# A flat opening with routing first, a third staging buffer, and one-hots in column pairs

**Profiler page.** The page is one execution under the profiler, slowest core; times in us unless marked ns, Lnnn a source line. Parts: engine busy times, 40 slices in busy tenths (PEclk is TensorE's granted clock), DMA queues, the critical chain, the costliest instruction groups (busy, mean ns, idle before and its releaser), DMA issues.

```text
span 715.1 us, 19902 instructions
## 1 busy us (share of the span) xinstructions
PE 690.4 (97%) x6436; PEld 599.0 (84%) x6437; DVE 372.8 (52%) x728; ACT 397.2 (56%) x823; POOL 211.6 (30%) x313
## 2 busy tenths in 40 slices
PE   7999999989987899999999999999999999999997
PEld 6777777779876788888888888888888888888886
DVE  6788887668999543323332332333233222237666
ACT  4777767577764464554554454455455445555442
POOL 3000000010000535445444444554545344121110
PEclk9999999999999999999999999999999999999999
DMA  8467765484455533223222222322332223248765
GB/s 270 149 228 234 251 216 202 167 269 133 153 180 176 160 86 77 77 66 81 73 70 80 77 74 73 81 73 66 81 80 68 61 54 76 79 126 300 223 203 175
DMA packets 75303, 95.96 MB, mean 134 GB/s; under 512 B 43936, under 2 KB 52256, under 8 KB 75136
## 3 DMA queue, kind: packets, MB, share of 16 engines
q1 hardware_dynamic: 62784, 55.57, 26.0%
q0 software_dynamic: 12480, 39.86, 17.7%
HBM read 57.91 MB, written 28.18 MB: 120 GB/s over the span
## 4 chain that ended last, share of the span: by engine, by line
PE 80%; DVE 10%; DMA 4%; ACT 3%; issue 2%; SPq 0%; POOL 0%; DVEq 0%; POOLq 0%; ACTq 0%
PE bank L1441 33%; PE bank L1406 31%; DMA weight_stage<-in_wts 3%; PE bank L1417 3%; PE bank L1294 2%; DVE expert_weights L774 2%; PE bank L1335 2%; PE bank L1312 2%; PE bank L1286 2%; ACT expert_weights L557 1%; PE bank L1274 1%; PE bank L1324 1%; PE bank L1280 1%; PE bank L1356 1%; PE bank L1266 1%
## 5 line engine op out<-in xcount | busy, mean ns | idle before, releaser
L1441 PE MATMUL bank<-expert_weights,hidden_parts 128*128 (+1 forms) x2472 | 278.9, 273 | 1.6 <-DVE hidden_parts L1065 1.5
L684 ACT ACTIVATE hidden<-bank,b_columns 128x256 f32<-128x256 f32 x384 | 160.4, 472 | 204.8 <-PE bank L1406 201.9
L1406 PE MATMUL bank<-tile_rows_T,expert_weights 128*128 128x256 f16 x2304 | 262.5, 274 | 5.9 <-DMA tile_rows_T<-tile_rows 3.1
L1441 PEld LDWEIGHTS bank<-expert_weights,hidden_parts 128*128 128x128 f16 x2472 | 240.6, 98 | 31.7 <-DVE hidden_parts L1065 1.8
L1406 PEld LDWEIGHTS bank<-tile_rows_T,expert_weights 128*128 (+1 forms) x2304 | 226.2, 98 | 34.0 <-issue 6.7
L1065 DVE SCALAR_TENSOR_TENSOR hidden_parts<-hidden,hidden_parts 128x512 f16<-128x512 f32 x192 | 127.4, 690 | 167.2 <-ACT hidden_parts L689 167.1
L689 ACT ACTIVATE hidden_parts<-hidden 128x512 f16<-128x512 f32 x192 | 115.8, 632 | 0.0
L495 POOL DMA_INDIRECT expert_out_scratch<-y_rows,scatter_rows x64 | 72.5, 1133 | 53.7 <-POOL scatter_rows L491 53.7
L479 POOL DMA_INDIRECT tile_rows<-rows_scratch,gather_rows x64 | 66.7, 1043 | 38.6 <-POOL gather_rows L474 27.0
L1087 DVE SCALAR_TENSOR_TENSOR y_rows<-bank,b_rows 128x512 f32<-128x512 f32 x32 | 22.1, 692 | 84.4 <-PE bank L1441 81.9
L557 ACT ACTIVATE expert_weights<-weight_stage 128x1024 f32 (+1 forms) x38 | 39.8, 1056 | 26.9 <-DMA weight_stage<-in_wts 17.1
(11 more groups left out here) (178 smaller groups left out, 513.7 us busy)
## 6 DMA issues: line engine op xcount, KB each, us to landing
weight_stage<-in_wts POOLq DMA_DIRECT2D x20, 512.0 KB, 5.1
weight_stage<-in_wts SPq DMA_DIRECT2D x16, 512.0 KB, 4.3
expert_weights<-in_x SPq DMA_DIRECT2D x15, 512.0 KB, 5.3
rows_scratch<-normed_parts SPq DMA_DIRECT2D x8, 512.0 KB, 2.9
rows_T_scratch<-normed_T SPq DMA_DIRECT2D x8, 512.0 KB, 6.3
base_scratch<-expert_weights SPq DMA_DIRECT2D x8, 512.0 KB, 4.5
tile_rows_T<-rows_T_scratch SPq DMA_DIRECT2D x16, 256.0 KB, 4.0
weight_stage<-base_scratch SPq DMA_DIRECT2D x16, 256.0 KB, 3.7
```

The source lines that it names most:

```text
L684: ins = A(hb[:, k, i * TILE:(i + 1) * TILE], bank[UP_B[k]][:, i * TILE:(i + 1) * TILE], ACT.Silu, bias=b1s[:, ds(eb + (2 * k + i), 1)], sc ...
L1406: ins = mm(bank[UP_B[k]][:, i * TILE:(i + 1) * TILE], Wt[:, ds(e4 + c, 1), a, col:col + P].rearrange("p a n -> p (a n)"), xt[:, q, 2 * m + ...
L1441: ins = mm(bank[Y_B[q]][:, h * C:(h + 1) * C], hs[:, q, a, i, h * P:(h + 1) * P], Wt[:, ds(e4 + (2 + i // 4), 1), m, i % 4 * C:(i % 4 + 1) ...
```

**Starting point.**

- time, median of 3: 718.84 us (716.58 to 720.08)
- profiled execution: 716.79 us, span 715.1 us
- TensorE busy: 690.4 us, 97% of the span
- VectorE / ScalarE / GpSimd busy: 372.8 / 397.2 / 211.6 us
- chain that ended last, TensorE's share: 80%
- load of a weight chunk, issue to landing: 5.1 us (GpSimd's queue), 4.3 us (SyncE's queue)

**Task.**

```python
xn = layernorm(x)                       # x: 8 x 512 rows of 256
q, k, v = split(xn @ W_qkv.T);  q, k = relu(q) + eps, relu(k) + eps
attn = (q @ (k.T @ v)) / (q @ sum(k) + eps) @ W_out.T + b_out
gates = softmax(relu(xn @ Wr1 + br1) @ Wr2 + br2)        # 8 experts
tg, ti = top_k(gates, 2);  tg = softmax(tg / 2)
ffn = silu(xn @ Ws1 + bs1) @ Ws2 + bs2                   # shared expert, inner 1024
for e in range(8):
    ffn += sum(tg * (ti == e)) * (silu(xn @ We1[e] + be1[e]) @ We2[e] + be2[e])
out = x + attn + ffn
```

**Modification.** The opening's loops over tiles are written out. The third staging buffer is the buffer of gathered rows. Chunks 12 to 31 rotate through three buffers from GpSimd's queue, the last four come from SyncE's. Choice of experts, ranks and places move ahead of the first tiles' hidden parts; the four list products each move up by about one tile, and the last one no longer divides a tile. One-hots are stored with two columns of tokens side by side. GpSimd makes one indirect load of rows early into a buffer that is overwritten afterwards. Routed tiles wait for their own expert's chunks, where the first one waited for all.

```diff
-        oh = carve([4 * TB, P + COLS], f16)
+        oh_r, oh_c = carve([2 * TB, P, 2], f16), carve([2 * TB, COLS, 2], f16)
-        iota_p, iota_c = carve([P], f16), carve([COLS], f16)
+        iota_p, iota_c = carve([P, 2], f16), carve([COLS, 2], f16)
...
+        third = xg[:, :, :, :].rearrange("p a b c -> p (a b c)").bitcast(f32)
+        def place_of(c):
+            if c < CH_ATT:
+                return stage[:, c % 2, :], c % 2, c // 2 + 1
+            if c >= CH_POOL:
+                return stage[:, 1 - c % 2, :], 1 - c % 2, (c - CH_POOL) // 2
+            k = (c - CH_ATT + 2) % 3
+            return (stage[:, k, :] if k < 2 else third), k, (c - CH_ATT) // 3 + (CH_ATT // 2 + 1 if k < 2 else 0)
...
 # GpSimd
+            def chunk_in(c):
+                place, k, turn = place_of(c)
+                if c > CH_ATT:
+                    pool.wait_ge(w_lo, c)
+                pool.dma_start(place, wts[c]).then_inc(w_in[k], 16)
+            for c in range(CH_ATT, 21):
+                chunk_in(c)
             pool.wait_ge(n_d, NB * 4 + 4)
...
+            pool.indirect_dma_start(out=b2b[:, E, :].bitcast(f16), out_offset=None, in_=rows_d[:, :],
+                                    in_offset=bass.IndirectOffsetOnAxis(ap=idxc[:, 0, 0:1], axis=0)).then_inc(warm_in, 16)
...
 # ScalarE
             kxT_hi(b)
-            chunk(b - 1, 2)
+            chunk_hi(15)
             kvo_hi(b)
-            chunk(b, 1)
-            chunk(b, 2)
+            chunk_hi(16, 17)
             act.preload_act_table(ACT.Silu)
-            chunk(b, 3)
...
+            silus(0, 0, 0)
+            chunk_hi(18)
             act.wait_ge(n_d, NB * 4 + 4)
-            silus(0, 0, 0)
-            for i in (4, 5):
-                chunk(b, i)
             silus(1, 1, 0)
...
 # VectorE
-            h_parts(0, 0)
-            for i in (4, 5):
-                chunk(b, i)
-            choices()
-            h_parts(1, 1)
-            gates()
-            shared_out(0, 0, 0)
-            chunks(0)
-            h_parts(2, 0)
+            first_choice()
+            kvo_lo(NB - 1)
+            chunk_lo(16, 17)
+            attend(NB - 1, 1, NB // 2 - 1, LAST_B)
+            second_choice()
+            h_parts(0, 0)
+            chunk_lo(18)
             dve.wait_ge(rank_d, 1)
...
-            chunks(1)
             places()
+            h_parts(1, 1)
+            gates_first()
+            chunk_lo(19)
+            gates_last()
+            shared_out(0)
+            chunk_lo(20)
             dve.wait_ge(route_d, 1)
-            shared_out(1, 1, 0)
-            opening(1, 0, 0)
...
+            h_parts(2, 0)
+            one_hots(0)
+            chunk_lo(21)
+            shared_out(1)
+            chunk_lo(22)
+            h_parts(3, 1)
+            one_hots(1)
...
 # TensorE
             def expert_up(j, q, turn, e4=None):
+                pe.wait_ge(w_lo, e4 + (2 + CE))
...
+            ranks_product()
             down(0, 0, 0)
             opening_up(2, 0, 1)
-            ranks_product()
             down(1, 1, 0)
             opening_up(3, 1, 1)
-            down(2, 0, 0)
-            opening_up(4, 0, 2)
-            down(3, 1, 0)
             pe.wait_ge(te_d, 1)
...
             list_product(0, first=True)
+            down(2, 0, 0)
+            opening_up(4, 0, 2)
+            list_product(1)
+            down(3, 1, 0)
+            opening_up(5, 1, 2)
+            list_product(2)
+            down(4, 0, 0)
+            opening_up(6, 0, 3)
             list_product(3, last=True)
+            down(5, 1, 0)
+            opening_up(7, 1, 3)
+            down(6, 0, 0)
+            down(7, 1, 0)
-            pe.wait_ge(w_lo, 2 + NCH)
```

More of the change, by code:

```diff
@@ L46 @@
 NCH = (E + 1) * CE
-CH_OPEN = NCH - 2 * N1
+CH_ATT = 12
+CH_POOL = 32
 WARM = 44
@@ L171, in build_program @@
         br2s = carve([E], f32)
+        spot = carve([NG, E], f32)
         assert at[0] <= 8 * 2 * CHUNK
         at[0] = 8 * 2 * CHUNK
-        oh = carve([4 * TB, P + COLS], f16)
+        oh_r, oh_c = carve([2 * TB, P, 2], f16), carve([2 * TB, COLS, 2], f16)
         prow, pcol = carve([NG * 2], f16), carve([NG * 2], f16)
-        iota_p, iota_c = carve([P], f16), carve([COLS], f16)
+        iota_p, iota_c = carve([P, 2], f16), carve([COLS, 2], f16)
         tok = carve([NG * 2], f16)
@@ L209, in build_program @@
         consts_up, small_in, b2_in, bsum_done = sem("consts_up"), sem("small_in"), sem("b2_in"), sem("bsum_done")
-        w_in, wo_in, w_hi, w_lo = sem2("weight_loaded"), sem2("opening_weight_loaded"), sem("weight_hi_done"), sem("weight_lo_done")
+        w_in, wo_in, w_hi, w_lo = sem2("weight_loaded") + [sem("weight_loaded_third")], sem2("opening_weight_loaded"), sem("weight_hi_done"), sem("weight_lo_done")
         wr_hi, wr_lo = sem("router_weight_hi"), sem("router_weight_lo")
@@ L224, in build_program @@
         n_ps, n_d, den_d, z_d = sem("num_product"), sem("attended"), sem("den_done"), sem("z_done")
+        warm_d, warm_in = sem("first_gather_index"), sem("first_gather_in")
         te_d, te_ps, et_d = sem("tile_expert_column"), sem("tile_expert_row"), sem("tile_experts_done")
@@ L307, in _ @@
                 base_out(b, b % 2)
[L309 to L312, removed]
+            def chunk_in(c):
+                place, k, turn = place_of(c)
+                sp.wait_ge(w_lo, c + (0 if c == CH_POOL else 1))
+                sp.dma_start(place, wts[c]).then_inc(wo_in[k], 16)
             def rows_in(f, g, q):
@@ L325, in rows_T, with base_in, base_back @@
                     sp.dma_start_transpose(out=xt[:, q, :, h * P:(h + 1) * P], in_=xg[:, q, h, :]).then_inc(xt_in[q], 16)
[L327 to L330, removed]
+            def base_in(J):
                 sp.wait_ge(y_ev, J + 1)
[L332 to L338, removed]
+                sp.dma_start(base_o[:, J % 2, :], base_s[J % 2, J // 2]).then_inc(bs_in[J % 2], 16)
+            def base_back(J):
                 sp.wait_ge(y_ev, J + 3)
-                sp.dma_start(shared(base_s, g, q), ysb[:, q, :]).then_inc(y_st[q], 16)
+                sp.dma_start(base_s[J % 2, J // 2], ysb[:, J % 2, :]).then_inc(y_st[J % 2], 16)
             for u in range(2):
                 sp.wait_ge(xT_st[u], (NB // 2 + 1) * 16)
-            rows_in(2, 1, 0)
-            chunks(0)
[L345 to L351, removed]
+                sp.wait_ge(base_st[u], NB // 2 * 16)
+            for J in range(2):
+                base_in(J)
+            for J in range(2, 4):
+                rows_in(J, J // 2, J % 2)
+            for J in range(4):
+                rows_in(J + 4, (J + 4) // 2, J % 2)
+                base_back(J)
+                base_in(J + 2)
+            base_back(4)
+            base_in(6)
+            chunk_in(32)
+            chunk_in(33)
+            rows_T(0, 0, 0)
+            base_back(5)
+            base_in(7)
+            chunk_in(34)
+            chunk_in(35)
             rows_T(1, 1, 0)
+            base_back(6)
+            base_back(7)
             with sp.Fori(1, NP // 2) as g:
@@ L448, in _ @@
             count(iota_h, [[0, 1]], by_partition=1)
-            count(iota_p, [[1, P]])
-            count(iota_c, [[1, COLS]])
+            count(iota_p, [[1, P], [0, 2]])
+            count(iota_c, [[1, COLS], [0, 2]])
             count(tok[:, 0:NG], [[SEQ, NB // 2], [1, TB], [0, 2]], base=-(ROWS // 2), by_partition=TB)
@@ L455, in _ @@
             pool.tensor_scalar(second, second, SLOT, None, ALU.mult).then_inc(consts_up, 1)
-            with pool.Fori(0, CH_OPEN // 2) as g:
+            with pool.Fori(0, CH_ATT // 2) as g:
                 for q in range(2):
@@ L461, in _, with chunk_in @@
                                    wts[ds(g * 2 + q, 1)].rearrange("a p n -> (a p) n")).then_inc(w_in[q], 16)
-            pool.wait_ge(n_d, NB * 4 + 4)
+            def chunk_in(c):
+                place, k, turn = place_of(c)
+                if c > CH_ATT:
[3 more added lines that the diff above has]
+                chunk_in(c)
+            pool.wait_ge(n_d, NB * 4 + 4)
+            for r in range(2):
+                pool.wait_ge(rows_st[r], (NB // 2 + 1) * 16)
+            pool.memset(idxc[:, 0, :], 0).then_inc(warm_d, 1)
+            pool.wait_ge(warm_d, 1)
+            pool.indirect_dma_start(out=b2b[:, E, :].bitcast(f16), out_offset=None, in_=rows_d[:, :],
+                                    in_offset=bass.IndirectOffsetOnAxis(ap=idxc[:, 0, 0:1], axis=0)).then_inc(warm_in, 16)
+            for c in range(21, 23):
+                chunk_in(c)
+            pool.wait_ge(warm_in, 16)
             pool.dma_start(b2b[:, :, :].rearrange("p e c -> p (e c)"),
@@ L466, in _ @@
             pool.dma_start(bob, bo.to_broadcast([P, C])).then_inc(b2_in, 16)
+            for c in range(23, CH_POOL):
+                chunk_in(c)
             pool.wait_ge(list_d, 1)
@@ L613, in chunk, with chunk_hi @@
                 split_hi(i % 2, b + (1 + i // 2), chunk_of(b * 2 + i, 0))
+            def chunk_hi(*cs):
+                for c in cs:
```

(138 more changed lines are left out.)

**After the run.** The edit saved 2.3% of the run time.

The changed kernel takes 701.92 us (median of 4, 700.74 to 702.97). Beside it on the same chip the kernel before took 719.46 us (median of 4). The ratio is 0.9768, 95% interval 0.9743 to 0.9792: faster by 17.5 us, and by the interval by 15.0 to 18.5 us. The profiled execution took 702.07 us with a span of 700.2 us.

The account below looks back on a forecast made before the run. TensorE was taken to bound the kernel, so only opening standstill could be won: 15.35 us of gaps + 2 us of clock - 3 us of wait, about 14, taken as 13, so 706 us from 718.84, range 699 to 716.

Parts of the forecast that it names:

- TensorE sets the end: Whole kernel: routed tiles run two runs of 48 products of 5.24 us without gap; only 15.35 us of opening standstill can be won.
- The first gap: TensorE standing 4.20 us between 140 and 150 us, for late weight chunks under two staging buffers; a third should remove it.
- The second and third gap: TensorE standing 3.51 us (190 to 200) and 4.55 us (220 to 230), waiting for one-hots; earlier routing builds later sets in time.
- 3 us at the first list product: Wait kept at the first list product, VectorE and ScalarE having other work ahead; estimated 3 us, less if pairs are quick.
- The fourth gap: TensorE standing 3.09 us between 240 and 250 us; goes, as the list is complete about four runs before the first routed tile.
- The clock: Opening stretches behind two of the gaps, with the clock granted at 0.83 and 0.94: some 2 us more to win.
- The sum: Opening: 15.35 us of standstill + 2 of clock - 3 of wait, about 14 us, taken as 13 us.
- small new waits: Allowance for new waits in the kernel, for which about 14 us of gain was taken as 13 us.
- Slower, by routing that holds back early tiles: Early tiles: routing ahead of VectorE's attention and hidden parts delays TensorE; 20 us new waits against 14 regained, 725 us; slower 0.06.

**Why the prediction was nearly right, and where a step failed.**

**Main cause.** The change made the kernel 17.5 us faster (719.46 to 701.92 us). The largest part is the new order of the opening: routing ahead of the tiles' hidden parts on VectorE, the weight chunks placed between them to match, and each list product about one tile earlier on TensorE. Undoing the order alone, with the rest of the change kept, took 711.26 us, 9.3 us above the changed kernel (10.2 us when each time is taken as a ratio to that of the kernel before, run beside it). Of these, 8.4 us lie at the first two routed tiles: TensorE stands 1.9 us ahead of the first, for a reason that the trace does not name, and 3.7 us for the late rows of the second, and the run of products behind takes 8.00 us in place of 5.24. Undoing the third buffer alone cost 2.5 us and the pairs alone 3.0 us (3.4 and 4.3 us by such ratios). The order without these two, but with the smaller parts of the change, took 710.54 us against 717.68 us for the kernel before, 7.1 us faster. The third buffer and the smaller parts, with the old order and old one-hots, brought 2.6 us. The smaller parts were in all these runs, so what they give is not shown.

**TensorE sets the end, and only its standstill can be won: right.** It stood 15.35 us in four gaps of the opening before, and 2.75 us in two after. It runs as many instructions as before, 6,436, and a run of 48 products takes 5.24 us in both.

**The first gap, 4.20 us near 140 to 150 us, was said to come from late weight chunks, and to go with the third buffer: the cause was right, but the gap did not go.** In the kernel before the gap is two waits, 1.5 us for VectorE's attention parts and 2.8 us for ScalarE's first silus. The chain of waits leads through a load to these parts (start us, us, what):

```profile
134.29 4.01 DMA weight_stage<-in_wts
...
138.32 1.07 ACT expert_weights L557
...
139.41 1.23 DVE expert_weights L774
140.64 0.67 DVE kv_out_parts L858 x2
```

With the third buffer and the smaller parts in the old order, and the old one-hots, TensorE stands 1.7 us there. With the new order, the pairs and only two buffers it is 1.5 us, as in the changed kernel. So either the buffer or the order mends most of it, and neither all. What the prediction put at nothing is a wait that the order itself makes: VectorE does five steps of the choice of experts just ahead of the attention parts that TensorE waits for. The chain of waits of the changed kernel shows it:

```profile
140.25 0.42 DVE expert_weights L1011
...
142.07 0.43 DVE expert_weights L1015
...
142.52 0.77 DVE kv_out_parts L907 x2
...
143.34 2.82 PE bank L1394 x24
```

These steps take 140.25 to 142.50 us, longer than the wait of 1.5 us. With the order undone and the rest kept, the attention parts were waited for only 0.2 us. The prediction had this only as the danger by which the kernel would become slower, and it is real, but small.

**The second and third gap, waits for one-hots, were said to go but for 3 us at the first list product: right in kind, the wait was 1.2 us.** One reading was short: of the second gap only 2.0 us were a wait for one-hots, 1.5 us were for hidden parts, and these went too. The 3 us were too large because no row priced the pair form. It nearly halves the time of a set; the groups of VectorE in the changed kernel:

```profile
L1106 DVE TENSOR_TENSOR expert_weights<-expert_weights 128x2048 f16<-128x2048 f16 x4 | 4.9, 1218 | 0.0
L1103 DVE TENSOR_TENSOR expert_weights<-expert_weights 128x1136 f16<-128x1136 f16 x4 | 3.0, 749 | 0.1
L1099 DVE TENSOR_TENSOR expert_weights<-expert_weights 128x1136 f16<-128x1136 f16 x4 | 3.0, 742 | 0.0
```

The same three took 2286, 1334 and 1337 ns before. A set costs 1.22 + 0.75 + 0.74 = 2.71 us in place of 4.96 us. With the old layout in the new order the first list product waited 3.5 us, near the 3 us that was forecast: 1.2 + 2.25 = 3.45. The pairs put the values of two columns of tokens side by side, so that the innermost step of the repeated operand is 1 where it was 0. The length of a row changed with it (199 values before), and no run parts the two. The Trainium skill, "VectorE: DVE Perf Modes", section "What auto-detection actually checks", states that an operation of two tensors makes two results a cycle where every tensor is of 16 bits with a step of 1 or -1. Its section "The perf-mode tier table (the rule you actually need)" has 1224 ns for 2048 elements (bf16) of such an operation. The trace agrees, with 1218 ns.

**The fourth gap, 3.09 us for the rows of the first routed tile, was said to go since the list is complete four runs ahead: right.** The list is complete at 212.3 us and TensorE reaches that tile at 233.25 us, four runs of 5.24 us later, and waits for nothing. With the old order put back on all engines, and third buffer and pairs kept, TensorE stood again: 1.9 us ahead of the first routed tile and 3.7 us for the rows of the second. That the tile waits only for its own expert's chunks was not tried by itself.

**The clock was given 2 us: too small.** Stretches at 0.83 and 0.94 were counted; another, of 230 to 240 us at 0.89, was not. TensorE's busy time for the same instructions of the opening fell from 104.5 to 101.0 us, so the term was 3.5 us.

**The sum.** From the last attention product of batch 6 to the first routed tile the gaps fell from 15.5 to 2.75 us, and 12.7 + 3.5 us of clock make the 16.2 us by which this stretch became shorter in the profiled executions. The forecast was 13 us. To it come 1.8 us at the list product (1.2 in place of 3), 1.5 us of clock (3.5 in place of 2) and about 1.4 us kept for small new waits that did not show; the 1.5 us of gap that stayed go off. These make 16.2 us. That the missed clock and the missed wait at the first gap cancel, 1.5 us each, is luck.

**Slower, by routing that holds back early tiles: not so here, but near.** With only TensorE's list products put back where they were, and the rest of the change kept, the kernel took 719.53 us, against 717.68 us for the kernel before: 12.9 us of waits for hidden parts, in four waits, because VectorE waits to build a set of one-hots until the last one is read, and had the hidden parts behind the set. So the gain holds only where the orders of both engines fit each other.

**What to carry to other kernels.**

Where one engine's step stands in another's way at each tile, read the order of both engines as one schedule. With the rest of the change in place, putting four products back by about one tile on TensorE alone took away the whole gain: 719.53 us in place of 701.92. A buffer more and a cheaper operation relieved the same late engine, so on top of the order they brought 5.6 and 6.2 us one at a time and 8.6 us together; a gain should be counted per wait, not per part. Where a 16-bit operation repeats a value, lay two neighbouring values side by side innermost: here 2048 elements took 1218 ns in place of 2286.

**What the runs showed of the hardware that was not expected.**

A gap of TensorE can cost more than its length. With the old one-hots in the new order alone, the first list product began 3.5 us late, and the run of 48 products behind it took 6.91 us; in the changed kernel the wait was 1.2 us and that run took 5.24 us. With the third buffer kept as well, and only the old one-hots put back, it was again 3.5 and 6.91 us. The chain of waits of the order alone:

```profile
179.24 0.70 PE bank L1538 x16
179.94 6.91 PE bank L1499 x48
```

The window from 180 to 190 us has the clock at 0.84 there: part of it ran at 1.2 GHz and the rest at 2.4. So the 2.3 us that the pairs take off this wait gave back 1.7 us more. Not every wait cost as much: behind two waits of 2.8 us, in the kernel with only the list products put back, the runs took 5.42 and 5.41 us.

Reading the one-hots with a step of two elements cost TensorE little, but not nothing: a list product that did not wait (16 matmuls) took 0.57 to 0.58 us in the changed kernel and 0.53 to 0.54 us in the kernel before. In four products that is about 0.2 us.
